# One ScalarE copy for both score banks, and both masks on GpSimd

**Profile.** One profiled execution on the slowest core, in us unless ns is written; L12 is line 12 of the kernel. 1 busy time (PEld: TensorE's weight loads), 2 busy tenths in 40 slices (PEclk: granted clock), 3 DMA queues, 4 the chain that ended last, 5 costly groups with the idle time before them and its releaser, 6 DMA issues.

```text
span 503.4 us, 15965 instructions
## 1 busy us (share of the span) xinstructions
PE 461.0 (92%) x5704; PEld 365.7 (73%) x5704; DVE 372.3 (74%) x985; ACT 312.3 (62%) x544; POOL 174.8 (35%) x278
## 2 busy tenths in 40 slices
PE   3068999999999999999999999999999999999996
PEld 2046777878778787877777787777778787777775
DVE  3878686878868787787878777786877788585651
ACT  3345758576674757667575766757476675748561
POOL 4416143341515234251523425151442425143210
PEclk9999999999999999999999999999999999999999
DMA  2500302020110202011020202002020200202000
GB/s 64 115 14 3 55 12 54 6 60 3 26 40 10 52 10 52 0 35 27 10 52 10 52 0 52 10 10 52 10 52 0 57 5 10 43 12 44 12 3 10
DMA packets 45780, 14.46 MB, mean 29 GB/s; under 512 B 35641, under 2 KB 45625, under 8 KB 45753
## 3 DMA queue, kind: packets, MB, share of 16 engines
q1 hardware_dynamic: 45000, 13.80, 13.4%
q10 hardware_dynamic: 752, 0.30, 0.3%
HBM read 3.61 MB, written 2.10 MB: 11 GB/s over the span
## 4 chain that ended last, share of the span: by engine, by line
PE 79%; DVE 11%; ACT 4%; issue 4%; ACTq 1%; DVEq 0%
PE x L910 16%; PE x L1064 13%; PE p_s L948 12%; PE p_s L966 9%; PE x L1037 7%; PE x L1075 6%; PE p_f L935 4%; DVE log_sb L729 4%; PE x L1009 3%; ACT disp L516 3%; PE x L1020 3%; PE x L989 2%; PE x L1045 2%; DVE arg L695 2%; DVE s_sb L701 2%
## 5 line engine op out<-in xcount | busy, mean ns | idle before, releaser
L440 POOL TENSOR_TENSOR s_sb<-s_sb,causal 128x256 f32<-128x256 f32 x128 | 94.0, 734 | 264.0 <-ACT s_sb L501 264.0
L701 DVE TENSOR_TENSOR s_sb<-p_s,causal 128x384 f32<-128x384 f32 x128 | 71.0, 555 | 59.9 <-PE p_s L948 57.4
L948 PEld LDWEIGHTS p_s<-feat 64*64 64x64 f32 x2048 | 78.6, 133 | 41.6 <-issue 35.6
L948 PE MATMUL p_s<-feat 64*64 64x256 f32 (+3 forms) x2048 | 100.2, 311 | 5.5 <-DVE s_sb L701 4.9
L501 ACT ACTIVATE s_sb<-p_s 128x384 f32<-128x384 f32 x128 | 62.5, 488 | 52.4 <-PE p_s L948 52.0
L496 ACT ACTIVATE feat<-arg,f_bias 128x512 f32<-128x512 f32 x128 | 89.7, 714 | 0.9
L695 DVE TENSOR_SCALAR arg<-p_f,f_low,f_high 128x512 f32<-128x512 f32 x64 | 51.6, 806 | 30.5 <-PE p_f L935 30.4
L1064 PE MATMUL x<-w_sb,hid_t 128*128 128x128 f32 x512 | 65.7, 281 | 0.0
L1064 PEld LDWEIGHTS x<-w_sb,hid_t 128*128 128x128 f32 x512 | 59.6, 191 | 6.6 <-issue 6.6
L695 DVE TENSOR_SCALAR arg<-p_g,f_low,f_high 128x512 f32<-128x512 f32 x64 | 51.4, 802 | 0.0
L966 PE MATMUL p_s<-s_sb,vw 128*32 128x128 f32 x1536 | 48.6, 274 | 2.6 <-DVE s_sb L701 2.2
(11 more groups left out here) (129 smaller groups left out, 797.1 us busy)
## 6 DMA issues: line engine op xcount, KB each, us to landing
xin<-in_L_attn_x_dram SPq DMA_DIRECT2D x32, 64.0 KB, 2.4
out_dram<-out_sb SPq DMA_DIRECT2D x32, 64.0 KB, 2.1
se_rows<-n_L_ffn_slot_embeds_dram SPq DMA_DIRECT2D x1, 256.0 KB, 5.2
w_f<-in_L_ffn_w_dram SPq DMA_DIRECT2D x1, 256.0 KB, 5.4
w_sb<-in_L_ffn_w_dram SPq DMA_DIRECT2D x1, 256.0 KB, 4.7
stack_t<-stack SPq DMA_TRANSPOSE x16, 4.4
bqkv_bc<-in_L_attn_bqkv_dram ACTq DMA_DIRECT2D x1, 192.0 KB, 5.1
wqkv_f<-in_L_attn_Wqkv_dram SPq DMA_DIRECT2D x1, 192.0 KB, 5.0
```

The costliest lines, as they stand in the source:

```text
L440: pool.tensor_tensor(v, v, m, ALU.mult).then_inc(mb_ok, 1)
L701: nc.vector.tensor_tensor(s_sb[:, p, 0, :], p_s[:, 0, 0:384], causal[:, :], ALU.mult).then_inc(ea_ok, 1)
L948: mm = nc.tensor.matmul(p_s[rows:rows + 64, u, o:o + hi - lo], f[:, T + keys:T + keys + 64], f[:, lo:hi], start=True, stop=True, skip_grou ...
```

**Old kernel.**

| | before |
|---|---|
| time, median of 3 | 505.28 us |
| time of the profiled execution | 505.23 us |
| its span | 503.4 us |
| TensorE busy | 461.0 us, 92% |
| VectorE busy | 372.3 us, 74% |
| ScalarE busy | 312.3 us, 62% |
| GpSimd busy | 174.8 us, 35% |
| granted TensorE clock, mean | 0.999 |
| chain that ended last | TensorE 79%, VectorE 11%, ScalarE 4%, issue 4% |
| VectorE, copy with mask of bank 0 | 128 x 555 ns |
| GpSimd, mask of 128x256 | 128 x 734 ns |
| GpSimd, product of 128x512 (L411) | 16 x 1042 ns |
| ScalarE, feature exponential of 128x512 | 128 x 714 ns |

**Reference program.**

```python
qf = _features(q, omega, quad_nodes, quad_weights)      # exp(clip(...)), 64 per head
kf = _features(k, omega, quad_nodes, quad_weights)
...
kv_cur = jnp.cumsum(kv_prod, axis=2) + kv_state[:, :, None]
k_cur = jnp.cumsum(k_ch, axis=2) + k_state[:, :, None]
ctx = jnp.einsum('bhtf,bhtfd->bhtd', q_ch, kv_cur)
den = jnp.maximum(jnp.einsum('bhtf,bhtf->bht', q_ch, k_cur), 1e-06)
out_ch = ctx / den[..., None]
```

**Change tried.**

`evac_a` on VectorE is gone. ScalarE copies both banks, 2 x 384 columns, in one instruction, once both sets of scores are done. GpSimd masks both banks in one instruction of 2 x 2 x 128 columns, where it had masked 2 x 128 of bank 1. TensorE waits for the one copy. On ScalarE the exponential of features 6 moves from step 4 to step 5, behind the copy of that step and `slots_high`. The two semaphores of the copies become one (`ev_ok`).

```diff
--- before.py
+++ after.py
@@ -433,11 +432,11 @@
                 hold(pool, qkn_ok, count(b, 1, 1))
                 pool.tensor_tensor(stacked(1), parted(), stacked(0), ALU.subtract).then_inc(stlo_ok, 1)
 
-            def mask_b(b, p):
-                hold(pool, eb_ok, count(b, 8, p + 1))
-                v = s_sb[:, p, 1, :].rearrange("p (a t) -> p a t", t=128)[:, 0:3:2, :]
-                m = causal[:, :].rearrange("p (a t) -> p a t", t=128)[:, 0:3:2, :]
-                pool.tensor_tensor(v, v, m, ALU.mult).then_inc(mb_ok, 1)
+            def mask(b, p):
+                hold(pool, ev_ok, count(b, 8, p + 1))
+                v = s_sb[:, p, :, :].rearrange("p u (a t) -> p u a t", t=128)[:, :, 0:3:2, :]
+                m = causal[:, :].rearrange("p (u a t) -> p u a t", u=1, t=128)[:, :, 0:3:2, :]
+                pool.tensor_tensor(v, v, m.broadcast_to([128, 2, 2, 128]), ALU.mult).then_inc(mb_ok, 1)
 
             squares((0, 0))
             qk_apply((0, 0))
@@ -455,7 +454,7 @@
                         qk_apply(b1)
                     if s == 5 and nxt:
                         stack_low(b1)
-                    mask_b(b, s)
+                    mask(b, s)
                     if s == 2 and nxt:
                         residual(b1)
                         place_v(b1)
@@ -495,10 +494,11 @@
                 after(act, sb_ok, count(b, 8, p - 3))
                 nc.scalar.activation(feat[:, p % 4, :], arg[:, p % 4, :], ACT.Exp, bias=f_bias[:, 0:1]).then_inc(fe_ok, 1)
 
-            def evac_b(b, p):
+            def evacuate(b, p):
+                after(act, sa_ok, count(b, 8, p + 1))
                 after(act, sb_ok, count(b, 8, p + 1))
                 after(act, cx_ok, count(b, 4, p // 2 - 3))
-                nc.scalar.activation(s_sb[:, p, 1, :], p_s[:, 1, 0:384], ACT.Copy).then_inc(eb_ok, 1)
+                nc.scalar.activation(s_sb[:, p, :, :], p_s[:, :, 0:384], ACT.Copy).then_inc(ev_ok, 1)
 
             def ctx_copy(b, g):
                 after(act, cx_ok, count(b, 4, 2 * g + 2))
@@ -590,7 +590,7 @@
                         qk_root(b1)
                     if s == 4:
                         dispatch_exp(b)
-                    evac_b(b, s)
+                    evacuate(b, s)
                     if s < 3:
                         feature_exp(b, s + 3)
                     if s == 1 and nxt2:
@@ -599,9 +599,9 @@
                         if nxt:
                             stack_high(b1)
                         combine_exp(b)
-                        feature_exp(b, 6)
                     if s == 5:
                         slots_high(b)
+                        feature_exp(b, 6)
                         feature_exp(b, 7)
                         ctx_copy(b, 0)
                         nc.scalar.preload_act_table_set(GELU)
@@ -694,11 +694,6 @@
                 after(dve, fe_ok, count(b, 8, p - 3))
                 nc.vector.tensor_scalar(arg[:, p % 4, :], bank[:, :], f_low[:, 0:1], f_high[:, 0:1], ALU.max,
                                         ALU.min).then_inc(cl_ok, 1)
-
-            def evac_a(b, p):
-                after(dve, sa_ok, count(b, 8, p + 1))
-                after(dve, cx_ok, count(b, 4, p // 2 - 3))
-                nc.vector.tensor_tensor(s_sb[:, p, 0, :], p_s[:, 0, 0:384], causal[:, :], ALU.mult).then_inc(ea_ok, 1)
 
             def ctx_norm(b):
 
@@ -855,7 +850,6 @@
                         add_experts(bp)
                     if s == 3:
                         slot_maxima(b)
-                    evac_a(b, s)
                     if s == 0:
                         if first:
                             clip(b, 4)
@@ -938,8 +932,7 @@
 
             def scores(b, p):
                 after(pe, fe_ok, count(b, 8, p + 1))
-                after(pe, ea_ok, count(b, 8, p))
-                hold(pe, eb_ok, count(b, 8, p))
+                hold(pe, ev_ok, count(b, 8, p))
                 if p in (0, 6):
                     hold(pe, cs_ok, count(b, 2, p // 6))
                 for keys, rows, lo, hi, o in BLOCKS:
@@ -954,8 +947,7 @@
 
                 if a % 2 == 0:
                     scored = (6, 8)[a // 2]
-                    after(pe, ea_ok, count(b, 8, scored))
-                    after(pe, eb_ok, count(b, 8, scored))
+                    after(pe, ev_ok, count(b, 8, scored))
                     after(pe, v_ok, count(b, 1, 1))
                     after(pe, cs_ok, count(b, 2, a // 2))
                 after(pe, mb_ok, count(b, 8, 2 * a + 2))
```

More of the change, by code:

```diff
@@ L240, in build @@
         sb_ok = sem("sb_ok")
-        ea_ok = sem("ea_ok")
-        eb_ok = sem("eb_ok")
+        ev_ok = sem("ev_ok")
         mb_ok = sem("mb_ok")
```

**Estimate beforehand.** TensorE was taken to bound the kernel, busy for 92% of the span. Delays of 0.28 and 0.3 us, 0.58 us in each of 16 rows, made 9.3 us; 514 us was predicted, range 510.5 to 517.5.

**Outcome.** Run time went up by 1.3%.

The changed kernel takes 512.64 us (median of 4 runs, 512.24 to 512.71) against 505.31 us before (4 runs, 505.27 to 507.59). The ratio is 1.013, with a 95% interval of 1.0104 to 1.0155: slower by 1.3%. The profiled execution took 512.24 us with a span of 510.5 us; before it was 503.4 us.

What follows compares the result with a forecast made beforehand.

Steps and rivals of the forecast that it cites:

- Where TensorE is exposed: TensorE stands still for a copy of scores only in steps 0 and 5; elsewhere a copy 0.3 us later is hidden.
- The length of the copy: ScalarE's copy of 768 columns, estimated at 0.81 us from 487 ns for 384 columns and 1021 ns for 1024.
- Step 0: Little other work between two sets of scores: ScalarE's copy ends near 209.18, VectorE's at 208.89; TensorE goes on 0.28 us later.
- Step 5: Context products wait for the sixth pair's copy: ScalarE ends near 223.9, VectorE ended at 223.57; 0.3 us later.
- The sum of the forecast: Delays at the two places, 0.58 us in each of 16 rows, 9.3 us, with neither won back.
- VectorE's remaining waits: Waits on VectorE for token and slot maxima start when TensorE's products end, not when VectorE comes free from a copy.
- It gives nothing back: VectorE loses 71 us of work, but this was to bring no time back.

**Why the prediction was right in direction and size, and where its reasons fell short.**

The forecast was 514 us, slower, and 512.64 us was measured, against 505.31 before. The main cause is the longer copy of scores on ScalarE: one instruction of 768 columns takes 0.81 us where two engines copied side by side in 0.49 and 0.56 us, and TensorE waits for its end at step 0 of each of the 16 rows. With only the copy of step 0 cut to one bank, which leaves half of that pair of heads out, the kernel took 508.27 us against 512.64. The second place is step 5, where the copy and a delayed VectorE hold TensorE together. With VectorE's delay taken out of the way there a row still took 29.41 us, against 29.50 in the changed kernel and 29.05 before, so the copies alone account for 0.36 of the 0.45 us. VectorE's delay alone would hold step 5 just as long: with the copy there cut to one bank the row stayed at 29.52 us. A kernel with short copies at both places was not run.

- Where TensorE is exposed. The forecast named two places in a row, step 0 and step 5, and said that copies elsewhere are hidden. That is what happened: a row grew by 0.22 us at step 0 and 0.23 us in step 5, and by nothing in the other steps.
- The length of the copy. 0.81 us was worked out from 384 and 1024 columns; 809 ns was measured.
- Step 0, forecast 0.28 us, measured 0.22. The mechanism held: cutting the copy by 0.32 us brought TensorE on 0.32 us earlier. The size was off through two parts. The copy ended 0.34 us later after the row's first scores than VectorE's had (1.82 against 1.48 us), where the forecast's times give 0.29. Against that, TensorE started 0.10 us after the end of ScalarE's copy, where it had started 0.21 us after VectorE's; the forecast took the two hand-offs as equal.
- Step 5, forecast 0.3 us from the copy alone, measured 0.23 with two causes that end together. The copy alone is worth 0.14 us: with VectorE's stack copy moved behind the slot norms TensorE stood still 0.33 us for the long copy, and the row fell to 29.41 us. The copy ended within 0.02 us of where the forecast had it, 0.35 us later than VectorE's had beyond the shift from step 0, but TensorE followed 0.06 us after its end, where it had started 0.25 us after VectorE's. Only with the short copy and the moved stack copy together did the context products start 0.36 us earlier. In the last row of tokens, where the VectorE path is absent, the short copy alone brought them 0.33 us earlier. So that this term came out near 0.3 is in part luck: a path that the forecast had ruled out fills the gap. With the stack copy moved, the kernel took 511.53 us, still slower by 1.2%.
- The sum of the forecast, 9.3 us on 505.3, is 514.6 us, and 514 was named. Measured were 7.3 us.
- The step that failed is "GpSimd's mask grows from 0.73 to some 1.05 us and stays far from its readers", and with it that VectorE's remaining waits are untouched. The mask took 1.28 us. Its readers were in fact far, but two other things were near. One is GpSimd's own next product, `qk_n`, which applies the q and k norms of the next row and stands behind a mask in GpSimd's list. The other is what VectorE does beside the masks: the last operation of the norms' Newton iteration, 64 columns wide, for which `qk_n` waits, went from 0.23 to 1.18 us, and the copy of the stack from 0.28 to 0.60 us, ending 0.08 and 0.16 us after the mask beside them. `qk_n` started 0.4 us later than the shift from step 0 explains; the mask ahead of it in the list ended 0.22 us before that start, so that much at most is the Newton operation's part, and the rest is GpSimd's own list. Through `qk_n`, the stack copies and `slot_v` the slot transposes came 0.45 us late beyond the same shift. With GpSimd's masks cut back to one bank and the copy of step 5 short, the rows in which VectorE got its stack copy in first had the hidden layer 0.4 us earlier than the changed kernel; with the copy of step 5 short and the long masks they had it no earlier at all.
- The Trainium skill, page "SBUF — State Buffer", section "Who interferes with whom", says that a VectorE instruction in a 2-port mode, which a copy can be in, or one with two SBUF inputs beside a GpSimd instruction that reads SBUF, takes turns with GpSimd on a shared pair of ports, and that whoever comes first holds it for the whole instruction while "the other **fully blocks** (not throttle)". The trace agrees. The two stretched operations are a copy of f16 within SBUF and an operation with two SBUF inputs, and with the mask cut back to one bank the end of the Newton operation moved with the mask's end, again 0.08 us behind it. VectorE's clip of the features, which has one input from PSUM, kept its time (806 ns before, 810 after) although it runs beside `qk_n` on GpSimd. Which mode the copy ran in, the trace does not show.
- "It gives nothing back": true at the row's end. Of the 71 us taken from VectorE nothing arrived there, as its waits on TensorE only grew (the wait of one clip from 30.4 to 90.2 us), and the Newton operation and the stack copy took 19.3 us more in its place. VectorE did reach the Newton operation earlier, 11.86 us after the row's first scores instead of 12.20, and that helped to bring it beside the mask: before, the mask was over by then, and with the mask cut back to one bank the operation still took 0.63 us.

**What to carry to other kernels.**

Merging two copies that ran side by side on two engines made the consumer wait for one long instruction; what that costs is read at the few places where the consumer has no other work, times the number of rows. When work goes to GpSimd, look not only at who reads its result but at what VectorE has in flight then: here a small operation on a chain took five times as long. Look also at what stands behind the longer instruction in GpSimd's own list. When two paths end within 0.1 us of each other, removing either alone shows little (here 0.02 us more and 0.09 us less in a row), so both have to be removed, or a stretch found in which one is absent, before a cause is ruled out.

**What the runs showed that was not expected.**

- With GpSimd's masks and the copy of step 5 cut to one bank, a VectorE copy of 128x512 f16 took 0.28 us when it came 0.04 us ahead of a GpSimd operation and 1.28 us when it came 0.02 us behind it. Such a difference in order, between rows of one execution, made rows of 29.1 and of 29.9 us.
- A shorter mask on GpSimd, 0.74 instead of 1.28 us, made the kernel slower: 515.29 us against 512.64. In 8 of 14 rows GpSimd's next operation then arrived together with VectorE's copy and got ahead of it; the other six, at 29.41 to 29.44 us, were shorter than the changed kernel's 29.50. About 0.9 us of the difference lay ahead of the second row in the profiles.
- At the scores of step 1 TensorE started 0.10 us after the end of ScalarE's copy, where it had started 0.21 us after VectorE's. Before, it waited there for two semaphores and after for one, so no run shows whether the engine or the second wait makes the difference.
- A GpSimd product of 2x2x128 columns with a broadcast mask took 1280 ns, while one of 2x256 columns without a broadcast took 1042.
